# Graph attention with a gated mixture of experts: biases added through the features, ELU as max(x, -relu(1 - exp x)), four inverses spread by column-group products

## The edit

The biases go into the features instead of the weighed sum. (The rows of alpha sum to 1, so a bias added to every row of the features comes out of the weighted mean unchanged.) For the first layers the bias is row 65 of the weights, against a row of ones in the context; for the second layers GpSimd adds it to the copied features. The ELU, min(exp(x + b), 1) + max(x, -b) + b - 1 before, is now max(x, -relu(1 - exp x)): one exponential and one relu of 512 columns on ScalarE, where two exponentials of 256 columns stood, and one pass on VectorE, where three stood. For the layers L < 4 of the stream the inverses are no longer widened by VectorE and turned by four transposes, but spread by 16 products into column groups of 32, each with one column of the inverses, repeated 32 times, as its weights.

```diff
@@ -61,6 +61,7 @@
 PEELED = 4
 ROUTED_LOOPS = (SLOT_TILES - WEIGHTS_AHEAD - PEELED) // SLOTS_IN
 QUADS = HEADS // QUAD
+INVERSE_BY_COLUMNS = 4
 
 
 
@@ -71,6 +72,11 @@
 LAST = STREAM - 1
 PAIR = 2
 AHEAD = 4
+
+
+def second_layers_to(L):
+
+    return sum(1 for at in range(L + 1) if second_layer(at))
 
 
 def second_layer(L):
@@ -138,7 +144,7 @@
     return 2 * c0 + i * P - c0, 2 * c0 + cw + i * P - c0
 
 
-def build(nc, x, ctx_t, w0, w1, first_cols, w1_t, gates, bias_t, w_router, w_routed, w_shared, t_rows, slots, out):
+def build(nc, x, ctx_t, w0, w1, first_cols, w1_t, gates, bias_rows, w_router, w_routed, w_shared, t_rows, slots, out):
     with ExitStack() as stack:
         def sb(name, shape, dt=F32):
             return stack.enter_context(nc.sbuf_tensor(name, shape, dt))[(slice(None),) * len(shape)]
@@ -213,7 +219,7 @@
         sums = carve([P, PAIR, HV * HEADS], until="tail")
         o_inv = carve([P, HV * HEADS], until="tail")
         invb = carve([P, QUADS, N], until="tail")
-        bias = carve([P, 3, LAYERS * QUADS], until="tail")
+        bias_wide = carve([P, D], until="tail")
         stats = [carve([P, HV, 8], until="tail") for c in range(PAIR)]
         att = carve([P, QUADS, N], until="tail")
         inv_wide = att.rearrange("p a (h f) -> p (a h) f", f=FO)
@@ -221,12 +227,6 @@
         h0_t = [carve([P, KC, N], until="tail") for n in range(PAIR)] + [
             v.rearrange("p (k n) -> p k n", k=KC) for v in (spare_in[:, 2 * HV * D:3 * HV * D], spare_t)]
         rows = [[carve([P, HV, ROW], until="tail") for k in range(TOPK)] for n in range(PAIR)] + late_rows
-
-        def bias_col(kind, layer, quad):
-            a = layer * QUADS + quad
-            return bias[:, kind, a:a + 1]
-
-
 
         ps_c = bank("ps_c", [P, 2, 512])
         ps_pt = bank("ps_pt", [P, QUAD * HV * P])
@@ -263,7 +263,8 @@
         o_ready, o_read, exp_ready = sem("o_ready"), sem("o_read"), sem("exp_ready")
         sums_inverted, invb_turned, invb_copied = sem("sums_inverted"), sem("invb_turned"), sem("invb_copied")
         h0_ready, h1_ready, h1_turned, h1_read = sem("h0_ready"), sem("h1_ready"), sem("h1_turned"), sem("h1_read")
-        ld_bias, bias_ready = sem("ld_bias"), sem("bias_ready")
+        ld_bias, ones_ready, feat_biased = sem("ld_bias"), sem("ones_ready"), sem("feat_biased")
+        att_exped = sem("att_exped")
         x_norm_ready, x_norm_turned, x_norm_copied = sem("x_norm_ready"), sem("x_norm_turned"), sem("x_norm_copied")
         rows_copied, router_ready, router_exped = sem("rows_copied"), sem("router_ready"), sem("router_exped")
         both_ready, ranks_ready, ranks_read = sem("both_ready"), sem("ranks_ready"), sem("ranks_read")
@@ -324,10 +325,11 @@
             load_ctx(1)
             load_x(1)
             sp.dma_start(w0_sb[0:F_IN, :], w0).then_inc(ld_w0, 16)
+            sp.dma_start(w0_sb[F_IN:F_IN + 1, :], bias_rows[0:1, :]).then_inc(ld_w0, 16)
             sp.dma_start(gates_sb, gates.rearrange("(o d) -> o d", o=1).to_broadcast([P, 2])).then_inc(ld_gates, 16)
             sp.dma_start(w1_t_sb, w1_t.rearrange("(k p) n -> p k n", p=P)).then_inc(ld_w1_t, 16)
             sp.dma_start(w1_sb, w1.rearrange("(k p) n -> p k n", p=P)).then_inc(ld_w1, 16)
-            sp.dma_start(bias[:, 0, :], bias_t).then_inc(ld_bias, 16)
+            sp.dma_start(bias_wide, bias_rows[1:2, :].to_broadcast([P, D])).then_inc(ld_bias, 16)
             sp.dma_start(router_w, w_router.rearrange("(k p) e -> p k e", p=P)).then_inc(ld_router, 16)
             for n in range(PAIR, B):
                 load_x(n)
@@ -476,7 +478,23 @@
             for n in range(B):
                 power(n, n % PAIR)
                 make_mask(n, n % PAIR)
-            for n in range(B):
+            def add_bias(L):
+
+                pool.wait_ge(feat_copied, L + 1)
+                for m in range(HV):
+                    v = feat[L % PAIR][:, m, :]
+                    pool.tensor_tensor(v, v, bias_wide, ALU.add).then_inc(feat_biased, 1)
+
+            pool.wait_ge(ld_bias, 16)
+            add_bias(layer_of(0, 1))
+            power(B, 0)
+            copy_rows(0)
+            add_bias(layer_of(1, 1))
+            add_bias(layer_of(2, 1))
+            power(B + 1, 1)
+            copy_rows(1)
+            add_bias(layer_of(3, 1))
+            for n in range(PAIR, B):
                 power(B + n, n % PAIR)
                 copy_rows(n)
             for n in range(B):
@@ -563,6 +581,9 @@
                 if L >= PAIR:
                     pe.wait_ge(invb_copied, L - 1)
                 src = feature_sources(L)
+                if ORDER[L][1] == 0:
+                    pe.wait_ge(ones_ready, PAIR)
+                    src = [(ctx_sb[ORDER[L][0] % PAIR][0:F_IN + 1, :], w0_sb[0:F_IN + 1, :], None)]
                 for half in range(HV):
                     for k, (v, w, wa) in enumerate(src):
                         mm = pe.matmul(ps_f[:, half * D:(half + 1) * D], v[:, half * P:(half + 1) * P], w,
@@ -585,6 +606,8 @@
                 half, quad = u // 2, u % 2
                 if u == 0:
                     pe.wait_ge(feat_copied, L + 1)
+                    if second_layer(L):
+                        pe.wait_ge(feat_biased, HV * second_layers_to(L))
                     if L > 0:
                         pe.wait_ge(o_read, L)
                 pe.wait_ge(probs_copied, w + 1)
@@ -615,8 +638,14 @@
                 for quad in range(QUADS):
                     for half in range(HV):
                         a = half * HEADS + quad * QUAD
-                        v = inv_wide[:, a:a + QUAD, :].rearrange("p h f -> p (h f)")
-                        mm = pe.transpose(ps_f[:, quad * N + half * P:quad * N + (half + 1) * P], v, ident)
+                        cols = slice(quad * N + half * P, quad * N + (half + 1) * P)
+                        if L < INVERSE_BY_COLUMNS:
+                            for i in range(QUAD):
+                                mm = pe.matmul(ps_f[i * FO:(i + 1) * FO, cols], o_inv[:, a + i:a + i + 1].to_broadcast([P, FO]), ident,
+                                               start=True, stop=True)
+                        else:
+                            v = inv_wide[:, a:a + QUAD, :].rearrange("p h f -> p (h f)")
+                            mm = pe.transpose(ps_f[:, cols], v, ident)
                 mm.then_inc(invb_turned, 1)
 
             def turn_h1(L):
@@ -712,7 +741,7 @@
             nodes(0)
             first_wide(1)
             nodes(1)
-            pe.wait_ge(ld_w0, 16)
+            pe.wait_ge(ld_w0, 16 * 2)
             features(0)
             pe.wait_ge(ld_w1_t, 16)
             sum_columns(1)
@@ -908,9 +937,9 @@
 
             def elu_exponent(L):
                 act.wait_ge(o_read, L + 1)
-                for quad in range(QUADS):
-                    ins = act.activation(att_exp[:, quad, :], att[:, quad, :], ACT.Exp, bias=bias_col(0, ORDER[L][1], quad))
-                ins.then_inc(exp_ready, 1)
+                act.activation(att_exp, att, ACT.Exp).then_inc(att_exped, 1)
+                act.wait_ge(att_exped, L + 1)
+                act.activation(att_exp, att_exp, ACT.Relu, bias=1.0, scale=-1.0).then_inc(exp_ready, 1)
 
             def copy_x_norm(n):
                 act.wait_ge(x_norm_turned, n + 1)
@@ -1106,29 +1135,26 @@
             def invert_sums(L):
 
                 dve.wait_ge(probs_ready, UNITS * (L + 1))
-                link(dve.reciprocal(o_inv, sums[:, L % PAIR, :]))
+                ins = dve.reciprocal(o_inv, sums[:, L % PAIR, :])
+                if L < INVERSE_BY_COLUMNS:
+                    ins.then_inc(sums_inverted, 1)
+                    return
+                link(ins)
                 dve.tensor_copy(inv_wide, o_inv.rearrange("p (h o) -> p h o", o=1).to_broadcast([P, HV * HEADS, FO])
                                 ).then_inc(sums_inverted, 1)
 
             def divide(L):
 
-                c = L % PAIR
                 dve.wait_ge(o_ready, L + 1)
                 dve.wait_ge(invb_copied, L + 1)
                 dve.tensor_tensor(att, ps_o.rearrange("p (a n) -> p a n", a=QUADS), invb, ALU.mult).then_inc(o_read, 1)
-                dve.wait_ge(o_read, L + 1)
-                for quad in range(QUADS):
-                    ins = dve.tensor_scalar(elu[c][:, quad, :], att[:, quad, :], bias_col(1, ORDER[L][1], quad),
-                                            bias_col(2, ORDER[L][1], quad), ALU.max, ALU.add)
-                link(ins)
 
             def end_elu(L):
 
                 n, layer = ORDER[L]
-                c = L % PAIR
                 dve.wait_ge(exp_ready, L + 1)
-                dst, done = (h0_t[n], h0_ready) if layer == 0 else (elu[c], h1_ready)
-                dve.scalar_tensor_tensor(out=dst, in0=att_exp, scalar=1.0, in1=elu[c], op0=ALU.min, op1=ALU.add).then_inc(done, 1)
+                dst, done = (h0_t[n], h0_ready) if layer == 0 else (elu[L % PAIR], h1_ready)
```

(9 more changed lines are left out.)

## What the kernel has to compute

```python
def gat_layer(x, adj, W, a_self, a_neigh, b):      # x: [N, F], adj: [N, N], b: [H, F']
    feat = einsum('nf,hfo->hno', x, W)
    e = (feat . a_self)[:, :, None] + (feat . a_neigh)[:, None, :]
    e = leaky_relu(e, 0.2) + MASK_VAL * (1.0 - adj)[None, :, :]
    alpha = softmax(e, axis=-1)
    out = einsum('hnm,hmo->hno', alpha, feat) + b[:, None, :]
    return elu(concat_heads(out))
h = gat_layer(ctx, layernorm(x), W0, a_self0, a_neigh0, b0)
x = x + tanh(g_xattn) * gat_layer(h, layernorm(x), W1, a_self1, a_neigh1, b1)
x = x + tanh(g_ffn) * (routed top-2 experts + two shared experts)(layernorm(x))
```

## Baseline

| | |
|---|---|
| median of three runs | 406.56 us (405.89 to 406.83) |
| profiled execution, own time | 405.61 us |
| its span in the trace | 403.8 us |
| TensorE busy | 364.5 us, 90% |
| VectorE busy | 251.8 us, 62% |
| ScalarE busy | 217.9 us, 54% |
| GpSimd busy | 83.2 us, 21% |
| mean granted TensorE clock | 0.982 |

### Its profile

One profiled execution on the slowest core, in us unless ns is written; L12 is line 12 of the kernel. 1 busy time (PEld: TensorE's weight loads), 2 busy tenths in 40 slices (PEclk: granted clock), 3 DMA queues, 4 the chain that ended last, 5 costly groups with the idle time before them and its releaser, 6 DMA issues.

```text
span 403.8 us, 8136 instructions
## 1 busy us (share of the span) xinstructions
PE 364.5 (90%) x2668; PEld 319.1 (79%) x2669; DVE 251.8 (62%) x831; ACT 217.9 (54%) x512; POOL 83.2 (21%) x93
## 2 busy tenths in 40 slices
PE   6985874775999899999999999999999999999991
PEld 5663553554888788788888889999999999999980
DVE  1896999999877987882665424445444444444430
ACT  3879999896858648421111246454545555454310
POOL 7705140001000010107142000222213131313131
PEclk9999899899999999999999999999999999999997
DMA  6149498625004000099888221323232323332121
GB/s 183 47 183 391 210 296 316 265 83 211 0 32 183 0 2 28 0 354 419 339 335 291 37 43 36 39 41 41 41 41 40 39 40 40 45 43 27 23 25 14
DMA packets 30499, 48.69 MB, mean 121 GB/s; under 512 B 18640, under 2 KB 27008, under 8 KB 27520
## 3 DMA queue, kind: packets, MB, share of 16 engines
q1 hardware_dynamic: 25152, 41.92, 29.9%
q0 software_dynamic: 4080, 5.18, 8.1%
q10 hardware_dynamic: 1232, 1.15, 0.9%
HBM read 39.46 MB, written 8.77 MB: 119 GB/s over the span
## 4 chain that ended last, share of the span: by engine, by line
PE 79%; DVE 12%; ACT 4%; issue 2%; DMA 1%; POOL 0%; DVEq 0%; POOLq 0%
PE ps_c L797 20%; PE ps_o L815 12%; PE ps_c L662 12%; PE ps_pt L669 6%; PE ps_n L797 5%; PE ps_pt L579 5%; DVE weights L1086 5%; PE ps_n L662 4%; DVE weights L1102 3%; PE ps_o L594 3%; PE ps_f L568 2%; PE ps_n L669 2%; ACT weights L895 2%; ACT weights L901 1%; PE ps_n L536 1%
## 5 line engine op out<-in xcount | busy, mean ns | idle before, releaser
L797 PE MATMUL ps_c<-tile_t,weights 128*128 128x128 f32 x736 | 89.5, 275 | 0.0
L797 PEld LDWEIGHTS ps_c<-tile_t,weights 128*128 128x128 f32 x736 | 87.5, 192 | 1.2
L1152 DVE SCALAR_TENSOR_TENSOR gate_silu<-gate_tanh,ps_c 128x256 f32<-128x256 f32 x76 | 31.9, 420 | 81.9 <-ACT gate_tanh L999 66.9
L492 POOL DMA_INDIRECT out<-y_sb,tile_in x23 | 35.7, 1554 | 146.7 <-DVE y_sb L1340 146.7
L895 ACT ACTIVATE weights<-weights 128x256 f32<-128x256 f32 x128 | 63.1, 498 | 1.1 <-DVE weights L1102 1.0
L662 PE MATMUL ps_c<-x_norm_t,weights 128*128 128x256 f32 x240 | 56.6, 383 | 1.3 <-DVE hidden L1155 1.3
L1004 ACT ACTIVATE weights<-weights 128x2560 f32 x23 | 53.6, 2337 | 7.4 <-issue 7.4
L1086 DVE SCALAR_TENSOR_TENSOR weights<-weights 128x256 f32<-128x256 f32 x128 | 53.5, 480 | 5.6 <-ACT weights L882 4.5
L579 PE MATMUL ps_pt<-ident,weights 128*128 128x128 f32 x256 | 37.2, 293 | 20.2 <-ACT weights L901 20.2
L815 PE MATMUL ps_o<-weights,hidden 128*128 x230 | 53.6, 380 | 0.6 <-DVE hidden L1155 0.6
L579 PEld LDWEIGHTS ps_pt<-ident,weights 128*128 128x128 f32 x256 | 31.5, 152 | 26.3 <-issue 25.5
(11 more groups left out here) (183 smaller groups left out, 456.8 us busy)
## 6 DMA issues: line engine op xcount, KB each, us to landing
weights<-w_routed SPq DMA_DIRECT2D x8, 1920.0 KB, 14.4
weights<-t_rows SPq DMA_DIRECT2D x14, 1024.0 KB, 5.6
weights<-w_shared SPq DMA_DIRECT2D x1, 3840.0 KB, 15.5
tile_in<-slots SPq DMA_DIRECT2D x92, 32.0 KB, 1.8
slots<-pad_row SPq DMA_DIRECT2D x1, 1188.0 KB, 11.4
slots<-pad_row SPq DMA_DIRECT2D x8, 132.0 KB, 2.9
weights<-x SPq DMA_DIRECT2D x2, 256.0 KB, 3.1
x_in<-x SPq DMA_DIRECT2D x2, 256.0 KB, 4.3
```

The source lines that it names most:

```text
L492: pool.indirect_dma_start(out=out, out_offset=bass.IndirectOffsetOnAxis(ap=tile_in[:, slot, ID_COL:ID_COL + 1].bitcast(U32), axis=0), in_= ...
L797: mm = pe.matmul(ps_chunk[c][:, part * cw + i * P:part * cw + (i + 1) * P], ring[r % RING][:, a:a + P], tile_t[:, r % 2, k, :], start=(k = ...
```

## Timing with the edit

Run time stayed within half a per cent, down by 0.48%.

The changed kernel takes 406.07 us in the median of 20 runs (404.07 to 407.08). The kernel before takes 407.15 us in 20 runs, 0.6 us more than in the three of them known ahead. The two medians differ by 1.1 us. The ratio, taken over the runs themselves, is 0.9952 (95% interval 0.9933 to 0.9972): faster by 0.48%, or 1.9 us (1.1 to 2.7); one run of the kernel before, at 413.77 us, was in a slower state and is not in it. The forecast was 4 us less and 402.6 us.

A forecast was written before the change was run, and what follows sets the result against it. VectorE and ScalarE were taken to bound attention until about 99 us, TensorE afterwards. 3 us from attention plus 0.9 us at one division, about 4 us, gave 406.6 - 4 = 402.6 us, between 400.2 and 405.6 us.

The forecast's parts named there:

- the first term of the sum: Attention stage, 46 to 99 us: VectorE and ScalarE end about level, so it shrinks from 53 to about 50 us, 3 us.
- Less work on VectorE, 3.9 us from 46 to 99 us: Attention stage: three pairs of bias passes and three widening copies go, leaving VectorE 47.9 us of work instead of 51.8.
- ScalarE 0.4 us a layer more: Attention stage: two 512-column passes replace two half-width exponentials, adding 1.2 us there and bringing ScalarE to 48.1 us.
- GpSimd's bias sums have two units of slack: Second layers' biases, added by GpSimd: the sums have two units of slack; no cost was put in the sum.
- TensorE idles a third of the time, so it does not matter there: Attention stage: column-group products cost TensorE more instructions, but where it idles a third of the time; no cost counted.
- Two passes less at the sixth division give back 0.9 us: TensorE stage, at 128 us: TensorE idles 1.28 of 4.7 us behind a VectorE division; two fewer bias passes return about 0.9 us.

## Looking back

### Why the prediction was wrong in its size

The forecast was 402.6 us, 4 us less, within 400.2 to 405.6 us. The change makes the kernel faster, by 0.48% (0.28 to 0.67%), 1.9 us, and 406.07 us lies above the range. The main cause of the gain is the one forecast: VectorE, which worked 51.8 of 53 us in the attention stage, loses its bias passes and the widening copies of four layers. With extra transposes in TensorE's waits in both kernels, which nobody needs and which lift TensorE's clock, that is worth 2.7 us, 404.07 against 401.34 us. Of these, 1.2 to 1.5 us come from the column-group products: with transposes for all layers instead, and the same extra transposes, the kernel takes 402.87 us.

The step that failed is the first term of the sum, by which the attention stage (46 to 99 us) shrinks by 3 us. It held VectorE and ScalarE alone to set the length of the stage, and put TensorE, which idles a third of the time there, and GpSimd's bias sums at nothing. In the profiled runs the stage did not shrink: the gated sum starts at 92.75 instead of 92.79 us, and the inversion of sums behind it, the fifth, at 99.58 instead of 98.75 us. With the extra transposes in both kernels the stage is 2.3 us shorter at the gated sum and 1.4 at that inversion. From these landmarks, as estimates: TensorE at half rate took 2.2 us of the stage in the profiled runs, where the kernel before had one of its best clocks (0.982), GpSimd 0.9, and ScalarE 0.7, which is what is missing from 3 at the gated sum.

Point by point:

- **Less work on VectorE, 3.9 us from 46 to 99 us.** Right as an amount. The passes were 0.43 us each, and the copies that went 0.43 us. The stretch itself shows 5.2 us less (46.6 instead of 51.8), but at its end VectorE is also 0.83 us behind.
- **ScalarE 0.4 us a layer more.** It was 0.25 us: exponential and relu took 623 and 631 ns in place of two exponentials of 500 ns.
- **The stage shrinks by 3 us, since VectorE and ScalarE are then level.** The balance of the two engines was right in kind, too large by 0.7 us. With the extra transposes in both, the stage is 2.3 us shorter at the gated sum of the fourth layer (90.1 instead of 92.4 us). ScalarE became a limit (from 65 to 84.5 us it is busy 19.34 of 19.5 us), and VectorE waits 2.5 us before the second division, where it did not wait before the change. Putting the relu back on VectorE brought that division 1.3 us forward and yet gave 401.99 instead of 401.34 us.
- **GpSimd's bias sums have two units of slack.** Half wrong: TensorE's wait for them has slack, but VectorE pays. Its maximum of 0.42 us takes 0.85 us beside a sum, and the sums of the sixth layer fall on its critical stretch at 97 us. Without the sums (and without the bias of the second layers in the result) the fifth inversion starts 1.0 us earlier and the kernel takes 400.79 instead of 401.34 us, both with the extra transposes. The Trainium skill, in "SBUF — State Buffer", section "Who interferes with whom", says that a VectorE instruction with two SBUF inputs contends with a GpSimd instruction that reads SBUF. This trace agrees: the maximum reads two tensors in SBUF and takes 0.85 instead of 0.42 us.
- **TensorE idles a third of the time, so it does not matter there.** Wrong. TensorE's idle time brings its granted clock down, since filling that time brings it up; and at half rate its turns of eight transposes take 1.94 instead of 1.07 us, so that the engines behind it wait. The profile of before showed a clock of 0.95 and 0.91 in parts of this stage, and the forecast passed it over. In the profiled run after the change the clock was 0.51 from 36 to 50 us, where it had been 0.88, and the second division came 0.55 us later than before with less work ahead of it. From 86 to 92 us it was 0.72 instead of 1.00, and VectorE waited 1.73 us for TensorE at the gated sum. Extra transposes in the waits take the change from 406.07 to 401.34 us and the kernel before from 407.62 to 404.07 us. So both kernels lose to the clock, 3.5 us before and 4.7 after. About 1.5 us of either lies behind the stage, from the fifth inversion to the sixth division, where the clock rises from 0.94 to 1.00 in both. Where VectorE waits for TensorE, work taken from VectorE buys nothing: the change is worth 1.9 us without the extra transposes and 2.7 with them. The difference of 0.8 us is a reading of the middle values; the interval of the first, 1.1 to 2.7 us, just reaches the second. Half rate does not cost everywhere: with the extra transposes and without GpSimd's sums one run had a clock of 0.76 from 36 to 50 us and its second division no later (53.54 us) than with 1.00 (53.65 us). The Trainium skill, in "TensorE: Matmul & The Clock Gate", Part 1, says that a monitor sets the rate by how busy the engine has recently been. The runs agree: with the waits filled the clock rose from about 0.97 to 0.985 and more.
- **Two passes less at the sixth division give back 0.9 us.** Right. In the profiled runs that division starts 0.94 us later than before (129.60 against 128.66 us), and TensorE's next piece only 0.06 us later (132.72 against 132.66).

Together: 3.0 + 0.9 were forecast. As estimates, ScalarE took about 0.7 us of the first, GpSimd 0.5 to 0.8 us at the end, and the clock about 0.8 us, which leaves about 1.8 us. One part of the miss in the absolute time is the base: the kernel before took 407.15 us over twenty runs, not the 406.56 us of the first three, and the forecast subtracted from the lower.

Open is why the changed kernel loses its clock in some runs and not in others, and how much of it is the change's doing: that was not tried. Open is also how much of the profiled stage's 2.2 us goes back to a DMA, for which VectorE waits 0.83 us at 74 us in the changed kernel; the kernel before, and both kernels with the extra transposes, have no such wait there.

### What to carry to other kernels

Where VectorE or ScalarE sets the pace and TensorE waits, read the granted clock of the stretch before calling TensorE's room free; work that nobody needs, put into its waits, can be worth more than the change at hand (4.7 against 1.9 us here). When two engines are both nearly full, taking work from one buys only the distance to the other (with VectorE's passes gone, ScalarE was busy 19.34 of 19.5 us). A sum handed to GpSimd is not free for a VectorE that reads two tensors at that moment (a maximum took 0.85 instead of 0.42 us), even where nobody waits for the sum.

### What the runs showed of the hardware

- 84 extra transposes, placed in TensorE's waits and needed by nobody, took 3.5 us from one kernel and 4.7 us from the other; the granted clock, about 0.97 in the median without them, was 0.985 to 0.995 with them.
- A VectorE maximum over two tensors (128x256) took 0.82 to 0.85 us instead of 0.42 while GpSimd copied a tensor of 128x512 or added tensors of 128x256.
- Sixteen products into column groups of 32, shown as 32 matmuls, took 1.05 to 1.08 us of TensorE at full clock, where four transposes of 128 columns took 0.66 us.
- Eight transposes of 128x128 took 1.94 us at a granted clock of 0.5, and 1.07 us at 1.00.
